# Two grouped-query cross attentions: another order of the blocks, and four heads of 96 in three tiles of 128

## The edit

The blocks get another order. TensorE makes the scores of block 1 before the loop; in turn b it then does the transposes of b, the scores of b+2, the values of b-1 and the output product of b-2. ScalarE and VectorE have their lists rearranged to match. In the second attention alone (`packed`), the 384 query columns of a group go in three tiles of 128: each tile holds 96 columns of one of the first three heads and 32 of the fourth. The queries' eviction and the eviction before the output product move the fourth head's three pieces of 32 rows to or from their places, each with an instruction of its own.

```diff
+            packed = HD < P
+            NQ, QW, TAIL = (3, P, P - HD) if packed else (G, HD, 0)
...
-                        for h in range(G):
+                        for c in range(NQ):
                             to = next_bank()
                             for k in range(KC):
-                                mm = product3(pe, to[0:HD, :], [w[:, k, h * HD:(h + 1) * HD] for w in wq],
+                                mm = product3(pe, to[0:QW, :], [w[:, k, c * QW:(c + 1) * QW] for w in wq],
...
                     turn_v(NV - 1)
+                    scores(1)
 
                     def turn_E(b):
                         pe.wait_ge(s_EN, g * B + (b + 1 + n0))
+                        if b:
+                            pe.wait_ge(s_ET, g * B + (b + n0))
+                        elif not prep:
+                            pe.wait_ge(s_v, g * NV + (NV + v0))
...
-                        for h in range(G):
-                            mm = product3(pe, Y_, [x[0:HD, h * P:(h + 1) * P] for x in oT[b % 2]],
-                                          [w[0:HD, h, :] for w in wo], h == 0, h == G - 1)
+                        for c in range(NQ):
+                            mm = product3(pe, Y_, [x[0:QW, c * P:(c + 1) * P] for x in oT[b % 2]],
+                                          [w[0:QW, c, :] for w in wo], c == 0, c == NQ - 1)
...
                     for b in range(B):
-                        if b + 1 < B:
-                            scores(b + 1)
                         turn_E(b)
+                        if b + 2 < B:
+                            scores(b + 2)
+                        if b:
+                            values(b - 1)
                         if b >= 2:
                             out_product(b - 2)
-                        values(b)
                         if prep and b in (0, 2, 4):
                             turn_w(b // 2)
+                    values(B - 1)
                     out_product(B - 2)
                     out_product(B - 1)
...
-                            act.activation(oT[b % 2][0][0:HD, :], O_[0:HD, :], ACT.Copy).then_inc(s_oT, 1)
+                            high_ = oT[b % 2][0]
+                            for c in range(NQ):
+                                act.activation(high_[HD:P, c * P:(c + 1) * P], O_[c * TAIL:(c + 1) * TAIL, NQ * P:G * P],
+                                               ACT.Copy)
+                            act.activation(high_[0:HD, 0:NQ * P], O_[0:HD, 0:NQ * P], ACT.Copy)
+                            act.drain().then_inc(s_oT, 1)
                     exps(0)
                     for c in range(1, NV):
                         vT_out(g, c)
+                    exps(1)
                     for b in range(B):
-                        if b + 1 < B:
-                            exps(b + 1)
-                        o_out(b)
-                        if b == 5 and not last:
+                        if b + 2 < B:
+                            exps(b + 2)
+                        if b:
+                            o_out(b - 1)
+                        if b == 6 and not last:
                             act.wait_ge(s_wqkv, g * 48 + 96)
                             high(qkv)
+                    o_out(B - 1)
...
+                            if packed:
+                                dve.tensor_scalar(qT[c * TAIL:(c + 1) * TAIL, NQ, to], bank[HD:P, m % 2, :], scale, None,
+                                                  ALU.mult)
+                            dve.tensor_scalar(qT[0:HD, c, to], bank[0:HD, m % 2, :], add, scale, ALU.add, ALU.mult)
+                            dve.drain().then_inc(s_pjo, 1)
...
-                            dve.tensor_tensor(low_[0:HD, :], O_[0:HD, :], high[0:HD, :].bitcast(F32),
-                                              ALU.subtract).then_inc(s_ol, 1)
+                            for c in range(NQ):
+                                dve.tensor_tensor(low_[HD:P, c * P:(c + 1) * P], O_[c * TAIL:(c + 1) * TAIL, NQ * P:G * P],
+                                                  high[HD:P, c * P:(c + 1) * P].bitcast(F32), ALU.subtract)
+                            dve.tensor_tensor(low_[0:HD, 0:NQ * P], O_[0:HD, 0:NQ * P],
+                                              high[0:HD, 0:NQ * P].bitcast(F32), ALU.subtract)
+                            dve.drain().then_inc(s_ol, 1)
                     mx(0)
                     for c, (s, half) in enumerate([(s, half) for s in range(nsrc) for half in range(2)]):
+                        if c == NV - 1:
+                            en(0)
                         v_out(c, s, half)
-                    en(0)
+                    mx(1)
                     for b in range(B):
+                        dve.wait_ge(s_T, g * B + (b + 1 + n0))
+                        dve.tensor_copy(ET[b % 2], flat(T)).then_inc(s_ET, 1)
+                        if b + 2 < B:
+                            mx(b + 2)
                         if b + 1 < B:
-                            mx(b + 1)
+                            en(b + 1)
                         if b:
                             o_low(b - 1)
-                        dve.wait_ge(s_T, g * B + (b + 1 + n0))
-                        dve.tensor_copy(ET[b % 2], flat(T)).then_inc(s_ET, 1)
-                        if b + 1 < B:
-                            en(b + 1)
                         if b >= 2:
                             add_out(dve, g, b - 2, last)
```

More of the change, by code:

```diff
@@ L916, in gqa @@
             scale = float(HD) ** -0.5
-            NCH = 2 * G + 4 * nsrc
+            packed = HD < P
+            NQ, QW, TAIL = (3, P, P - HD) if packed else (G, HD, 0)
+            NCH = 2 * NQ + 4 * nsrc
             o = SCR
@@ L930, in gqa @@
             wv = (part(W0F + 8192 + KC * HD, KC, HD), part(WG + 2560, KC, HD))
-            wo = (part(take(G * D), G, D), part(WG + 3072, G, D))
+            wo = (part(take(NQ * D), NQ, D), part(WG + 3072, NQ, D))
             wq_raw, wk_raw, wv_raw = raw(WG, KC, G * HD), raw(WG + 2048, KC, HD), raw(WG + 2560, KC, HD)
-            wo_raw = raw(WG + 3072, G, D)
+            wo_raw = raw(WG + 3072, NQ, D)
             qT = view(take(G * TOK), G * TOK).rearrange("p (h n) -> p h n", h=G)
@@ L951, in gqa @@
             NV = 2 * nsrc
-            NCO = 2 * G + 2 * nsrc
+            NCO = 2 * NQ + 2 * nsrc
             v0 = 4 * 4 * before
@@ L974, in load_o @@
                 def load_o(g):
-                    sp.dma_start(wo_raw[0:HD], t[f"wo{L}"][ds(g, 1)].rearrange("a p k n -> (a p) k n")).then_inc(s_wo, 16)
+                    sp.dma_start(wo_raw[0:QW], t[f"wo{L}"][ds(g, 1)].rearrange("a p k n -> (a p) k n")).then_inc(s_wo, 16)
                 def store(g):
@@ L1131, in high_o @@
                     act.wait_ge(s_wo, g * 16 + 16)
-                    high([(wo_raw, wo)], HD)
+                    high([(wo_raw, wo)], QW)
                 act.wait_ge(s_wqkv, 48)
@@ L1211, in pool_f @@
                 with pool.Fori(0, KVH - 1, 1) as g:
-                    low([(wo_raw, wo)], g * 2 + 3, HD).then_inc(s_wos, 1)
+                    low([(wo_raw, wo)], g * 2 + 3, QW).then_inc(s_wos, 1)
                     if prep:
@@ L1256, in group @@
                     for half in range(2):
-                        for h in range(G):
+                        to = slice(half * 512, (half + 1) * 512)
+                        for c in range(NQ):
                             dve.wait_ge(s_pj, g * NCH + (m + 1))
-                            add = cols[0:HD, ds(g * G + (C_BQ3 + h), 1)] if bias else 0.0
-                            dve.tensor_scalar(qT[0:HD, h, half * 512:(half + 1) * 512], bank[0:HD, m % 2, :], add,
-                                              scale, ALU.add, ALU.mult).then_inc(s_pjo, 1)
+                            add = cols[0:HD, ds(g * G + (C_BQ3 + c), 1)] if bias else 0.0
+                            if packed:
[3 more added lines that the diff above has]
+                            dve.drain().then_inc(s_pjo, 1)
                             m += 1
@@ L2278, in lay_out @@
     back = lambda w, g, n: w.reshape(g, 4, n, D).transpose(0, 2, 1, 3)
+    packed = np.concatenate([np.r_[c * 96:c * 96 + 96, 288 + 32 * c:320 + 32 * c] for c in range(3)])
     for n in "qkv":
         a[f"w{n}1"] = heads(f(f"L1_xattn_W{n}").T, 4)
-    a["wo1"] = back(f("L1_xattn_Wo").T, 4, 96)
+    a["wq1"] = a["wq1"][..., packed]
+    a["wo1"] = f("L1_xattn_Wo").T.reshape(4, 384, D)[:, packed].reshape(4, 3, P, D).transpose(0, 2, 1, 3)
     wkv = f("L3_xattn_Wkv")
```

## The computation

```python
# L1: H, KV, HD = 16, 4, 96; keys and values from context and latents (256 per block)
q = (latents @ Wq.T).reshape(b, q_len, H, HD)
k = (hidden @ Wk.T).reshape(b, s_len, KV, HD)
v = (hidden @ Wv.T).reshape(b, s_len, KV, HD)
scores = jnp.einsum('bkgqd,bksd->bkgqs', q, k) * scale
attn = jax.nn.softmax(scores.astype(jnp.float32), axis=-1)
out = jnp.einsum('bkgqs,bksd->bkgqd', attn, v)
return out @ Wo.T
# L3: 32 query heads and 8 key heads of 128, keys and values from the context alone (128 per block), with biases
```

## The kernel as it stood

| what | value |
|---|---|
| median of 3 runs (lowest to highest) | 2042.17 us (2041.33 to 2044.64) |
| the profiled execution: its own time, its span | 2043.47 us, 2041.7 us |
| TensorE busy | 1753.7 us, 86% |
| VectorE, ScalarE, GpSimd busy | 57%, 30%, 18% |
| granted TensorE clock, mean | 0.937 |
| TensorE waiting in L1098 (values) for L1312 (copy of the transposed E) | 47.8 us, 48 times |
| TensorE waiting in L1076 (transposes) for L1289 (normalising) | 30.6 us, 22 times |
| one group of the second attention, in the chain of waits | 414.87 to 526.16 us |
| steady block of the second attention, in the chain of waits | transposes at 482.72 and again at 489.85 us |
| eviction of a block in the second attention: high half (L1169), low half (L1300), 96x512 | 593 ns, 676 ns |
| the same in the fourth: high half (L1166), low half (L1297), 128x512 | 687 ns, 742 ns |
| exponentials of a block in the fourth, in the chain of waits | 0.37 and 1.17 us |

### One profiled run, no edit

One profiled execution on the slowest core, in us unless ns is written; L12 is line 12 of the kernel. 1 busy time (PEld: TensorE's weight loads), 2 busy tenths in 40 slices (PEclk: granted clock), 3 DMA queues, 4 the chain that ended last, 5 costly groups with the idle time before them and its releaser, 6 DMA issues.

```text
span 2041.7 us, 23433 instructions
## 1 busy us (share of the span) xinstructions
PE 1753.7 (86%) x7960; PEld 1225.8 (60%) x7960; DVE 1168.3 (57%) x2003; ACT 609.9 (30%) x1840; POOL 367.3 (18%) x336
## 2 busy tenths in 40 slices
PE   3998569999999998996999989899998965799788
PEld 2766347676667673553767767676776744455344
DVE  6886662726354565747456373654637375465594
ACT  2776441313131231522223141322313123111121
POOL 3351322100202001004130321313022025000000
PEclk7999679999999999997999999999999997799989
DMA  5110200000000121000111111101111014000000
GB/s 189 34 37 11 80 1 4 21 15 23 15 23 16 62 82 57 0 1 0 51 43 41 38 50 60 48 36 43 43 36 58 21 44 136 0 0 0 1 12 30
DMA packets 26820, 74.73 MB, mean 37 GB/s; under 512 B 6456, under 2 KB 7800, under 8 KB 23560
## 3 DMA queue, kind: packets, MB, share of 16 engines
q1 hardware_dynamic: 19304, 58.59, 8.4%
q0 software_dynamic: 7456, 15.42, 2.9%
HBM read 62.84 MB, written 7.73 MB: 35 GB/s over the span
## 4 chain that ended last, share of the span: by engine, by line
PE 68%; DVE 14%; issue 6%; ACTq 3%; ACT 3%; DVEq 2%; POOL 2%; POOLq 1%; SPq 0%; DMA 0%
PE bank L71 31%; PE bank L2122 7%; PE bank L1098 4%; PE bank L2159 4%; PE bank L1041 4%; PE bank L1396 3%; PE bank L365 2%; DVE slab L1289 2%; PE bank L1076 2%; ACTq L1161 2%; DVE small L1281 2%; PE bank L1598 1%; DVE slab L1312 1%; PE bank L352 1%; DVEq L890 1%
## 5 line engine op out<-in xcount | busy, mean ns | idle before, releaser
L71 PE MATMUL bank<-x_part,x_part 128*128 128x512 f32 (+2 forms) x2176 | 619.6, 406 | 10.1 <-DVE X L1330 10.1
L71 PEld LDWEIGHTS bank<-x_part,x_part 128*128 128x128 f32 (+2 forms) x2176 | 401.8, 188 | 121.3 <-DVE X L1330 22.9
L1191 POOL TENSOR_TENSOR x_part<-slab,x_part 128x2048 fp32r<-128x2048 f32 (+5 forms) x50 | 157.9, 3178 | 405.8 <-ACTq L1128 405.0
L1158 ACT ACTIVATE slab<-bank,small 128x128 f32<-128x128 f32 (+1 forms) x384 | 149.3, 401 | 187.8 <-DVE small L1281 186.6
L71 PE MATMUL bank<-x_part_-4096_87,x_part 128*128 128x512 f32 x512 | 165.4, 401 | 8.5 <-DVE slab L1260 6.8
L1098 PE MATMUL bank<-slab 128*96 128x512 f32 (+1 forms) x256 | 129.5, 608 | 47.8 <-DVE slab L1312 47.8
L2122 PE MATMUL bank<-slab 128*128 128x512 f32 (+1 forms) x384 | 150.1, 548 | 0.7 <-ACT slab L2039 0.7
L1041 PEld LDWEIGHTS bank<-slab 96*128 96x128 f32 (+1 forms) x1024 | 127.8, 194 | 25.2 <-issue 24.1
L1281 DVE TENSOR_REDUCE small<-bank 128x4 f32<-128x512 f32 (+1 forms) x96 | 83.1, 866 | 96.5 <-PE bank L1041 96.5
L1041 PE MATMUL bank<-slab 96*128 96x128 f32 (+1 forms) x1024 | 131.1, 277 | 0.0
L71 PE MATMUL bank<-x_part_-4096_71,x_part 128*96 128x512 f32 x384 | 125.0, 401 | 1.7 <-DVE x_part L1235 1.7
(11 more groups left out here) (271 smaller groups left out, 2664.6 us busy)
## 6 DMA issues: line engine op xcount, KB each, us to landing
slab<-in_wq SPq DMA_DIRECT2D x8, 1024.0 KB, 4.7
slab<-in_wo SPq DMA_DIRECT2D x8, 1024.0 KB, 4.8
slab<-in_ctxT SPq DMA_DIRECT2D x2, 2048.0 KB, 7.9
quantised_gate_up<-slab SPq DMA_DIRECT2D x16, 256.0 KB
slab<-in_wq SPq DMA_DIRECT2D x4, 768.0 KB, 4.3
slab<-in_wo SPq DMA_DIRECT2D x4, 768.0 KB, 5.5
slab<-in_ctx SPq DMA_DIRECT2D x8, 256.0 KB, 2.8
x_kbd_part<-x_k_part SPq DMA_DIRECT2D x128, 16.0 KB
```

What stands on the lines that cost most here:

```text
L71: mm = pe.matmul(to, l, r, start=first and i == 0, stop=last and i == 2)
L1158: act.activation(Eb[b % 2][:, at:at + nk], bank[:, 2 * (b % 2) + at // 512, at % 512:at % 512 + nk], ACT.Exp, bias=nm[b % 2][:, h:h + 1], ...
L1191: pool.tensor_tensor(low_[0:n], w[0:n], high[0:n].bitcast(F32), ALU.subtract)
```

## Forecast, written ahead of the run

It took a ScalarE-VectorE ring to bound the second attention's loop and VectorE the fourth's; 7 us gained in the second and 12 to 24 lost in the fourth made 5 to 17 us slower: 2052 us, between 2018 and 2085.

## Timing with the edit

About level: a run takes 0.23% more time than it did.

The change makes the kernel a little slower: median 2047.62 us (8 runs, 2044.17 to 2053.84) against 2042.51 us (8 runs, 2040.01 to 2045.54), a ratio of 1.0023 with a 95% interval of 1.0014 to 1.0033, or 5.1 us between the medians. The forecast was 2052 us.

What follows compares the result with a forecast made beforehand.

Steps and rivals of the forecast that it cites:

- the ring: Second attention: maximum, exponentials, eviction, low half, add and copy wait on each other once a block, 8.2 us against TensorE's 7.13.
- split eviction and low half: Second attention, per block: eviction in four pieces about 1.3 us, low half about 1.45, estimated from 0.59 and 0.68 unsplit.
- five such turns: Fourth attention, against a group's gains: five blocks, each leaving VectorE idle about 1.1 us.
- the query products keep their saving: Second attention: packing removes 24 of 96 query matmuls a group, saving 5.6 us in each of four groups.
- About 4 us a group: Second attention: cost of five turns of the ring, less the earlier start, in each group.
- 2 us gained a group: Second attention: 5.6 us saved in the queries against about 4 us lost in the loop; 7 us in four groups.
- A group ends 1.5 to 3 us later: Fourth attention, nothing packed: net loss for each group, 12 to 24 us in eight.
- the earlier start: Fourth attention: blocks start one block ahead, a gain set against five such turns; no separate size given.
- the weight split that no longer delays exponentials: Fourth attention: a second gain set against five such turns; no separate size given.
- The sum: Both attentions together: 5 to 17 us slower, near 2052 us; chance of slower 0.58.

## Afterwards

### Why the direction held and the size did not

The main cause of the slowdown is an order within one engine's list. ScalarE makes the exponentials of block b+2 before it evicts block b-1, VectorE must have the eviction before it can go on to the next maximum, and the exponentials need that maximum. In the second attention this ring turns in 8.03 us a block where TensorE set 7.13 us before and needs only 6.45 us with the packing. With the two statements exchanged and nothing else, a block took 6.45 us, and the kernel 1958.70 us instead of 2047.62.

- **That the ring would close and set the pace: right.** The forecast gave it 8.2 us in the second attention; it took 8.03. The split eviction and low half, forecast at 1.3 and 1.45 us, took 1.36 and about 1.4. In the fourth attention the forecast left VectorE idle 1.1 us a block and counted five such turns, 5.5 us a group; VectorE stood 70.5 us in 64 blocks waiting for the eviction, about 1.1 us each, and the exchange of the two statements took 5.5 us off a group (87.3 to 81.8).
- **That the query products keep their saving: right.** Projections of a group went from 49.8 to 43.8 us; the forecast was 5.6 us less.
- **"About 4 us a group" for the ring in the second attention, and so "2 us gained a group": wrong in size and sign.** A group lost 2.7 us on average of the first three (110.2 to 112.8), and the third, in which the clock held before the change, lost 3.0 (109.6 to 112.7). There the part behind the projections grew by 9.1 us:
  - Four turns of the ring took 31.5 us where four blocks of before took 28.5: 3.0 us.
  - The term that was left out altogether is TensorE's clock, twice a group. The ring leaves TensorE waiting 2.45 us ahead of the values of block 5; the granted clock then stands at 0.50 of full speed, the lower of the two levels (1.2 against 2.4 GHz), and those values and the output product behind them take 3.73 + 3.15 us, where 1.73 + 2.08 is what they take at the full clock: 3.1 us.
  - At the group's start, behind a wait of 2.71 us for a normalising, transposes and scores take 1.65 + 2.88 us at a granted clock of 0.62 to 0.63, where 0.88 + 1.79 is what they take at the full clock: 1.9 us.
  - The remaining 1.1 us is a difference of these and was not traced; it would lie at the start and at the end, where eviction, low half and values of the last blocks follow one another with nothing beside them.

  In a run that only moved the moments of X in the last groups, the clock held at the end of the third group, and that group took 109.9 us instead of 112.7.
- **"A group ends 1.5 to 3 us later" in the fourth: wrong.** The first seven groups got shorter, by 1.1 to 1.7 us from the second on (88.4 to 88.9 before, 87.3 after). The ring's 5.5 us are there; what failed is the gain set against them, the earlier start and the weight split that no longer delays exponentials. The forecast put it at 2.5 to 4 us (5.5 less 1.5 to 3); it is 6.6 to 7.2. The last block's exponentials used to stand behind ScalarE's part of splitting the next weights into high and low halves (2.9 us), and started 73.4 us into the second group; now they start at 70.0. And the forecast put the end of a group at nothing: before the change the last normalising took 3.19 us there beside GpSimd's part of that split, and the output product that followed TensorE's wait for it (3.22 us) took 4.61 us at a granted clock of 0.63, as in each of the first seven groups (4.25 to 4.75 us); after it they take 0.94 and 2.77 us at full clock, 4.1 us less.
- **Left out: the last groups.** There the moments of X, its statistics for the next normalisation, stand behind the add, inside the ring. The fourth attention's last group went from 88.6 to 94.9 us; in one run with the moments moved out to where VectorE waits for exponentials, it took 90.9, and 1.6 us of that difference are the clock at the group's end.
- **The sum.** Forecast: 7 us gained in the second attention and 12 to 24 lost in the fourth. In the profiled pair: 13.2 lost from the second attention's start to the fourth's, 2.6 gained in the fourth. Both signs were wrong, and the errors cancel in part: that the total came out slower, 5.1 us against some 10, is in good part luck.

The two parts of the change spoil each other's margin. The order without the packing took 2041.47 us against 2043.36 of before, ratio 0.9987: its ring, without the split pieces, is covered by TensorE's 7.14 us. The packing in the old order took 2051.89 us, ratio 1.0038, because the old order has another ring, through maximum, low half, copy, values and scores. It took 6.81 us before, just under TensorE's 7.13; with the split low half it takes 7.95. So packing shortened the engine that set the time, and lengthened the ring that lay right under it in either order.

Left open: the share of the clock in the median. In the profiled execution, which was the longest of eight, it fell in all four groups of the second attention; its mean granted clock was 0.938, that of the other seven 0.940 to 0.941, so it probably fell less there, but in which groups no profile tells.

### What to carry to other kernels

When a pipeline is made one stage deeper, write down each engine's list for one turn and follow every wait around it: an instruction for the newest block that stands ahead of one for the oldest, on an engine that both need, can close a ring through all engines in between. Before work is taken from the engine that sets the pace, find the ring right beneath it; what the saving adds to a link there can use it up. And look at what only the first or last group does: it may stand inside the ring.

### What the runs showed of the hardware

TensorE's clock fell in some executions and not in others, at the same place of the same code: behind a wait of 2.45 us in the last blocks of a group, the granted clock was 0.50 in one profile and 1.00 in another, worth 2.8 us a group. The Trainium skill's page "TensorE: Matmul & The Clock Gate" (Part 1, section "What's actually happening") says of a kernel's start that the number of matmuls at the lower rate varies from run to run. The two groups agree with that for the middle of a kernel, though they belong to two kernels, with the same code in that group.

VectorE's normalising of 128x512 in the fourth attention took 0.69 us alone and 3.17 us (3.19 in the chain of waits) where GpSimd's split of the next weights ran beside it (before the change, block 7, at 1126.40 us). After the change the last normalising starts before that split, and the mean fell from 964 to 718 ns. The Trainium skill's page "SBUF — State Buffer" (section "SBUF: two separate sides") says that a VectorE instruction with two SBUF inputs and a GpSimd instruction that reads SBUF take turns on one pair of ports, each for its whole length; the 3.17 us agree with that, but no run here took the two apart.

A copy of 32x128 on ScalarE took 267 ns and one of 96x384 487 ns, where the 96x512 of both had taken 593 ns: the four pieces with their drain cost 1.36 us, more than twice the whole.
